# W transforms of a spectral-filter block as 64x64 tiles of the PE array, two token tiles at a time

## What was changed

`wdft` and `iw` now take two token tiles in one call. For each pair they issue four fp32 matmuls of 64 rows by 64 columns with the 64x64 block alone, one at each quarter of the array (`tile_position`). The two row halves of the input (two image rows) go to two PSUM banks, the two tiles of the pair to the two partition halves of these banks. The token order in DRAM views and in the buffers follows (`rows_of`, `IW_TILES`), and the semaphores count four per pair. In a slot the pair stands in one place and waits for both side banks; `SIDE` is reordered so that the pairs fit. All loops of the engines' programs are written out.

```diff
-    ([(L1, 1)], [(L1, 2), (IW, 0)]),
-    ([(L1, 3), (IW, 1)], [(IW, 2), (NL1, 0)]),
-    ([(IW, 3), (WD, 0)], [(L2, 0)]),
-    ([(WD, 1), (L2, 1)], [(L2, 2)]),
-    ([(WD, 2), (L2, 3)], [(NL2, 0), (NL2, 1)]),
-    ([(IH, 0), (WD, 3)], [(TR, 0)]),
-    ([(IH, 1), (TR, 1)], [(TR, 2)]),
+    ([(L1, 1)], [(L1, 2)]),
+    ([(IW, 0), (IW, 1)], [(L1, 3)]),
+    ([(IW, 2), (IW, 3)], [(NL1, 0), (L2, 0)]),
+    ([(L2, 1)], [(WD, 0), (WD, 1)]),
+    ([(L2, 2)], [(L2, 3)]),
+    ([(WD, 2), (WD, 3)], [(NL2, 0), (NL2, 1), (TR, 0)]),
+    ([(IH, 0), (TR, 1)], [(IH, 1), (TR, 2)]),
     ([(IH, 2), (TR, 3)], [(IH, 3)]),
 )
+HT = P // 2
+PAIRED = (WD, IW)
+IW_TILES = (0, 2, 1, 3)
...
+def run_slots(body):
+    for s in range(NBATCH):
         body(s, s)
...
-            def wdft(n, t, p, bk):
-                pe.wait_ge(s1_norm, n * TPB + t + 1)
-                pe.matmul(bk[:, 0:C], w_fwd, x1n[:, p, t], start=True, stop=True).then_inc(wdft_done, 1)
+            def halves(dst, mat, src, done):
+
+                for th in range(2):
+                    for h2 in range(2):
+                        rows, to = slice(h2 * HT, (h2 + 1) * HT), slice(th * HT, (th + 1) * HT)
+                        pe.matmul(dst[h2][to, 0:C], mat[rows, rows], src(th, h2)[rows], start=True, stop=True,
+                                  tile_position=(h2 * HT, th * HT)).then_inc(done, 1)
+
+            def wdft(n, j, p, banks):
+                if j == 0:
+                    pe.wait_ge(s1_norm, n * TPB + 3)
+                else:
+                    pe.wait_ge(s1_norm, (n + 1) * TPB)
+                halves(banks, w_fwd, lambda th, h2: x1n[:, p, 2 * th + j], wdft_done)
...
-            def iw(n, t, bk):
-                if t == 0:
+            def iw(n, j, banks):
+                if j == 0:
                     pe.wait_ge(v_in, (n + 1) * 4 * DMA)
-                pe.matmul(bk[:, 0:C], w_inv, v3[:, t], start=True, stop=True).then_inc(iw_done, 1)
+                halves(banks, w_inv, lambda th, h2: v3[:, 2 * j + th], iw_done)
...
+                        paired = kind in PAIRED
+                        if paired and part % 2 == 1:
+                            continue
+                        for k in range(i, i + 1 + paired):
+                            if k >= 2:
+                                emptied(n, *work[k - 2][2:])
```

## What the kernel has to compute

```python
def conv(x, w1, b1, w2, b2):                 # x: 4 x 64 x 64 x 384
    xf = jnp.fft.rfft2(x, axes=(1, 2), norm='ortho')
    xr, xi = xf.real.reshape(B, Hf, Wf, nb, bs), xf.imag.reshape(B, Hf, Wf, nb, bs)
    o1r = gelu(einsum(xr, w1[0]) - einsum(xi, w1[1]) + b1[0])
    o1i = gelu(einsum(xi, w1[0]) + einsum(xr, w1[1]) + b1[1])
    o2r = softshrink(einsum(o1r, w2[0]) - einsum(o1i, w2[1]) + b2[0], 0.01)
    o2i = softshrink(einsum(o1i, w2[0]) + einsum(o1r, w2[1]) + b2[1], 0.01)
    return jnp.fft.irfft2(o2r + 1j * o2i, s=(H, W), axes=(1, 2), norm='ortho')

def ffn(t, w_in, b_in, w_out):               # 384 -> 1536 -> 384
    return gelu(t @ w_in.T + b_in) @ w_out

x = x + conv(ln(x), ...)                     # ln: over the channels
t = x.reshape(4, 4096, 384)
out = t + ffn(ln(t), ...)
```

## The kernel as it stood

| what | value |
|---|---|
| time, median of 3 | 2272.13 us |
| span of the profiled execution | 2273.8 us |
| TensorE busy | 2110.7 us, 93% |
| VectorE busy | 1341.5 us, 59% |
| ScalarE busy | 861.5 us, 38% |
| granted TensorE clock, 0 to 200 us | 0.78 of full speed |
| the same from 560 us on | 1.00 |
| forward W matmuls (L1056) | 119.6 us busy |

### One profiled run, no edit

The page is one execution under the profiler, slowest core; times in us unless marked ns, Lnnn a source line. Parts: engine busy times, 40 slices in busy tenths (PEclk is TensorE's granted clock), DMA queues, the critical chain, the costliest instruction groups (busy, mean ns, idle before and its releaser), DMA issues.

```text
span 2273.8 us, 36318 instructions
## 1 busy us (share of the span) xinstructions
PE 2110.7 (93%) x13340; PEld 1249.7 (55%) x13340; DVE 1341.5 (59%) x2762; ACT 861.5 (38%) x1403; POOL 171.6 (8%) x307
## 2 busy tenths in 40 slices
PE   4567789999999999999999999999999999999999
PEld 2345555555555555555555555555555555555554
DVE  6678766566556656655665565555565554444543
ACT  5446643444444344444434333333333322222221
POOL 2123610000000000000000000000000000000000
PEclk8778889999999999999999999999999999999999
DMA  7756732323334223333323232332222122111100
GB/s 236 205 154 199 207 98 67 95 76 102 108 111 112 71 73 98 98 111 111 100 69 91 60 88 84 84 84 84 56 60 81 57 57 65 45 48 49 42 28 28
DMA packets 162901, 209.89 MB, mean 92 GB/s; under 512 B 20170, under 2 KB 154446, under 8 KB 162772
## 3 DMA queue, kind: packets, MB, share of 16 engines
q1 hardware_dynamic: 157568, 200.98, 31.4%
q10 hardware_dynamic: 5204, 7.11, 1.1%
HBM read 106.60 MB, written 75.50 MB: 80 GB/s over the span
## 4 chain that ended last, share of the span: by engine, by line
PE 68%; DVE 12%; issue 7%; DMA 7%; SPq 3%; ACT 2%; POOL 1%; DVEq 0%; ACTq 0%; POOLq 0%
PE bank L1208 26%; PE bank L1219 25%; PE bank L1062 7%; PE bank L1188 4%; DMA l1in<-gf 4%; DVE z L701 4%; PE bank L1118 3%; SPq L355 3%; PE bank L1193 2%; DVE x L789 2%; DVE region_out L781 1%; DVE stats L757 1%; DMA cols<-spectrum_w 1%; DVE gf L670 1%; DVE region_out L783 1%
## 5 line engine op out<-in xcount | busy, mean ns | idle before, releaser
L1219 PE MATMUL bank<-wout_hi,region_out 128*128 128x384 f16 x3072 | 811.3, 326 | 0.0
L1208 PE MATMUL bank<-region_in,win_hi 128*128 128x512 f16 x2304 | 686.7, 380 | 6.6 <-issue 5.7
L1039 ACT ACTIVATE region_out<-bank,bin_sb,down 128x512 f32<-128x512 f32 x384 | 298.1, 776 | 813.4 <-PE bank L1208 813.4
L1219 PE MATMUL bank<-wout_lo,region_out 128*128 128x384 f16 x1536 | 500.6, 326 | 2.6 <-issue 2.6
L1208 PE MATMUL bank<-region_in,win_lo 128*128 128x512 f16 x1152 | 437.3, 380 | 0.0
L1219 PEld LDWEIGHTS bank<-wout_hi,region_out 128*128 128x128 f16 x3072 | 300.3, 98 | 199.5
L1208 PEld LDWEIGHTS bank<-region_in,win_hi 128*128 128x128 f16 x2304 | 220.4, 98 | 235.7 <-issue 27.7
L783 DVE SCALAR_TENSOR_TENSOR region_out<-region_out,up 128x512 f16<-128x512 f32 x384 | 288.4, 751 | 13.7
L781 DVE TENSOR_SCALAR region_out<-region_out,up 128x512 f16<-128x512 f32 x384 | 184.3, 480 | 186.3 <-ACT region_out L1039 153.0
L701 DVE SCALAR_TENSOR_TENSOR z<-bank,lam,relu 64x192 f32<-64x192 f32 x512 | 212.6, 415 | 34.8 <-ACT relu L930 21.2
L1219 PEld LDWEIGHTS bank<-wout_lo,region_out 128*128 128x128 f16 x1536 | 150.3, 98 | 112.2 <-issue 22.5
(11 more groups left out here) (92 smaller groups left out, 1743.6 us busy)
## 6 DMA issues: line engine op xcount, KB each, us to landing
x<-x_dram SPq DMA_DIRECT2D x36, 768.0 KB, 5.7
cols<-spectrum_w SPq DMA_DIRECT2D x32, 768.0 KB, 6.8
l1in<-gf SPq DMA_DIRECT2D x128, 192.0 KB, 3.9
inverse_h<-y SPq DMA_DIRECT2D x32, 768.0 KB, 4.0
region_in<-inverse_h SPq DMA_DIRECT2D x128, 192.0 KB, 4.3
out_dram<-x SPq DMA_DIRECT2D x32, 768.0 KB, 5.0
x1t<-x_dram SPq DMA_DIRECT2D x28, 768.0 KB, 6.9
spectrum_w<-y SPq DMA_DIRECT2D x92, 192.0 KB, 3.1
```

Source lines behind the costliest of these rows:

```text
L1039: act.activation(h32[m % HBUF], bank[m % 2][:, 0:NT], ACT.Gelu, bias=bin_sb[:, m:m + 1], scale=down[:, 0:1]).then_inc(gelu_done, 1)
L1208: mm = pe.matmul(bank[m % 2][:, 0:NT], w[:, k, hid], xa[:, s, k], start=(i == 0), stop=(i == last))
L1219: mm = pe.matmul(bank[2 + t][:, 0:C], h16[m % HBUF][:, s, t * P:(t + 1) * P], w[:, m], start=(m == 0 and part == 0), stop=(m == MT - 1 and ...
```

## On the chip

Slower: a run takes 1.3% more time than it did.

The kernel after the change takes 2302.6 us (median of four, 2300.55 to 2304.18). The ratio to the kernel before is 1.0133, 95% interval 1.0116 to 1.0149: it is slower, by 31 us. The profiled execution spans 2298.7 us, 24.9 us more than before.

The account below looks back on a forecast made before the run. TensorE was taken to bound the kernel where the change acts. The terms summed as 2272 + 44 (pairs) + 5 (ahead of the slots) - 8 (loops) = 2313 us, stated as 2308 us, range 2222 to 2372 us.

Parts of the forecast that it names:

- slower as the likelier side: Whole kernel: chances given as slower 0.55, same 0.07, faster 0.38.
- main term: Transform pairs in the slots: 0.33 to 0.65 us more for each of 90, +30 to +58 us, +44 in the middle.
- a term that it set to zero: Pairs needing two empty side banks right behind L2 blocks: counted 0, because the new order spreads the L2 blocks.
- TensorE as the bound: Between 640 and 1200 us: TensorE bounds the kernel, busy 541.3 of 560 us at full clock.
- How long a pair takes: Pairs on TensorE: five steps of 0.32 us plus two shape changes, 1.62 to 1.94 us against 1.29 today.
- way to the other side: Quarters side by side: 0.65 us plus up to 0.32 a pair, 90 pairs save 29 to 58 us; faster 0.38.
- The side banks: Pairs in slots need two empty banks behind L2 blocks, whose shrink already holds TensorE 22.8 us; counted 0.
- The loops: Unrolled loops give back at most TensorE's issue stalls, 5.7 and 2.6 us: -8 us.
- The stretch ahead of the slots: The 38 pairs before the slots sit in a stretch with idle time and add perhaps 5 us.

## Afterwards

### Why the prediction was right on the time and wrong on the cause

The forecast was 2308 us with a range of 2222 to 2372 and slower as the likelier side. The time was 2302.6 us. But its main term was wrong, and a term that it set to zero took its place.

**TensorE as the bound: right.** In the slots TensorE of the kernel before was busy 97% of the time at full clock (640 to 1200 us), so each stall there moves the end.

**How long a pair takes: wrong, in size and in sign.** The prediction held that the two fp32 passes of each quarter would hold back the next quarter in program order, five steps of 0.32 us, plus the changes of array shape: 1.62 to 1.94 us for two tiles against 1.29 before, +44 us over 90 pairs. The trace shows the eight passes as two waves of four, 0.38 us apart, and 0.90 us for a pair with all overheads. The prediction's way to the other side, all quarters side by side in both passes, had 0.65 to 0.97 us for a pair, and that is what happened. With full-size matmuls put back in the otherwise changed kernel, it took 2337.65 us instead of 2302.6: the quarters save 35 us as they stand. The Trainium skill, TensorE: Matmul & The Clock Gate, Part 3, says that matmuls start and end in program order; the prediction stretched that to two passes of one fp32 matmul that are neighbours in the program. The trace does not fit that reading: in all 128 pairs the four records that carry the semaphore increments, the second passes, start behind the four first passes. Whether the program itself holds them in this order or the engine puts them so, the records do not say.

**The side banks: counted as 0, and this was the main cause.** The prediction said that pairs need two empty banks right behind L2 blocks, and then that the new order made up for it. Instead the second forward pair of each of the 14 slots with forward transforms came half a block behind the fourth L2 block and waited 2.92 us for that block's shrink (1.76 us), which VectorE did behind 1.64 us of normalisation. Waits for the shrink between 320 and 1300 us rose from 12.1 to 52.1 us. With only the table of side work reordered, so that no forward pair stands right behind an L2 block, the kernel took 2233.64 us, 69 us less than after the change. With only the normalisation moved behind the shrink it took 2256.76 us, 45.8 us less. Both are faster than the kernel before (ratios 0.983 and 0.9924, where the kernel after has 1.0133). That these waits, with the half clock behind them, turn the gain into a loss is thus shown by two independent edits.

**The clock: not in the prediction.** At each of the 14 long waits the granted clock went from 2.4 to 1.2 GHz, for 3.4 us and once for 6.8, and TensorE did its matmuls at half speed: about 1.7 us more in a slot, 26 us in all. When the wait was 1.36 us there was no dip in these slots. The quarters alone do not cause the dips: with quarters and without the waits there was none, and with full-size matmuls and waits of 3.1 us they came at 7 of the 14. Why at 14 of 14 in one kernel and at 7 of 14 in the other stays open. The Trainium skill, TensorE: Matmul & The Clock Gate, HAM oscillation, describes how waits between bursts of matmuls bring the clock down again and again. The rows here show the same with waits of 2.9 us.

**The loops: near.** The prediction gave at most 8 us back. The kernel before with its loops written out and nothing else took 2264.67 us, ratio 0.9957 (0.994 to 0.9974), which is 10 us at a median of 2276.88 us on that chip, with 6 to 14 us in the interval, so 8 us lies inside.

**The stretch ahead of the slots: +5 us forecast; 8.3 us measured, and 11.1 us against the kernel with written-out loops.** TensorE's waits in the first 290 us for the low half of the spectrum (VectorE's `y`) rose from 3.0 to 20.3 us and those for normalised tiles (`x1n`) from 29.4 to 41.1, while those for transfers of columns fell from 24.5 to 11.3; the mean granted clock fell from 0.82 to 0.73. A likely reason is that a pair waits for more and frees its banks later than single tiles did, which was not tried apart. With full-size pairs the first slot began later still, at 323.4 us instead of 319.7, so this too is of the pairs and not of the quarters.

**The sum.** For the slots with forward transforms: 40 us of waits + 26 us of clock - 22 us of faster pairs (56 x 0.39) = +44 us, where 33.5 us were measured against the kernel with written-out loops. Some 10 us of other gains stay open. The prediction's own terms add up to 2313 us; it said 2308 without a reason for the 5 us. The forecast of +36 us and the +31 us measured are near each other by chance: the prediction had pairs 44 us slower and waits at 0, and the pairs were 35 us faster while waits and clock cost more than that.

### What to carry to other kernels

Two matmuls put together to gain 0.39 us also need two PSUM banks at the same instant; look at what empties the bank in front, follow it through the other engine's queue (here 1.64 + 1.76 us), and only then place the pair. Price a stall of a few us on a busy TensorE at more than its own length, as here 2.9 us cost another 1.7 us through the clock in each of 14 slots; with full-size pairs half of the waits did. When a faster instruction makes a kernel slower, put the old instruction back in the new order: that one run tells the instruction from the order.

### What the runs showed of the hardware

Four 64x64 fp32 matmuls at the four quarters of the array, 384 columns each, cost 0.90 us of TensorE together, where two 128x128 ones cost 1.29 us. Their eight weight loads were all done within 0.21 us of the start, by TensorE's weight-load timeline:

```profile
1041.01 0.21 PEld L1050 LDWEIGHTS bank<-region_in,mats 64*64 64x64 f32 x8 [0.42 <-issue]
1041.82 0.10 PEld L1223 LDWEIGHTS bank<-wout_hi,region_out 128*128 128x128 f16 x1 [0.60 <-issue]
```

Of the 0.90 us, 0.26 us are no streaming; the passage to quarters and back costs at most that, so a pair pays even between runs of full-size work. Waits of TensorE of 2.9 us in an otherwise full stretch brought half clock at 14 of 14; waits of 1.36 us (one 1.54) in the same place at 0 of 14; waits of 3.08 us (one 3.26) with full-size pairs at 7 of 14. The length of the wait does not decide alone: in the kernel before with written-out loops a wait of 2.85 us at 333 us brought none, and with the normalisation moved behind the shrink one of 1.97 us at 1356 us did.
